# First attention of a two-layer MoE block: where the heads are spread for the score pass

**Profile.** How to read it: one execution, slowest core, us unless ns; L and a number is a source line. 1 busy time by engine, 2 the same in 40 slices (tenths; PEclk the granted TensorE clock), 3 DMA queues, 4 the chain that set the end, 5 groups by cost and what they waited for, 6 DMA issues and landing times. The chain is left out here.

```text
span 1733.6 us, 37703 instructions
## 1 busy us (share of the span) xinstructions
PE 1473.4 (85%) x12116; PEld 1306.1 (75%) x12116; DVE 1137.5 (66%) x2983; ACT 791.0 (46%) x1631; POOL 790.3 (46%) x915
## 2 busy tenths in 40 slices
PE   2529999999999996999994448882899999996999
PEld 2527777777777764999994446771899999996999
DVE  6357666666666662767664965551788888884777
ACT  3404555555555554666562435551444444441222
POOL 5133555555555552555553107775244444442110
PEclk9999999999999997999997559996899999998999
DMA  5974444434434423888883722221766676642231
GB/s 170 239 193 142 126 123 125 119 121 133 120 118 126 121 57 109 250 250 250 249 252 116 228 98 84 85 86 49 249 216 218 218 216 213 214 147 90 82 86 60
DMA packets 168491, 266.39 MB, mean 154 GB/s; under 512 B 20784, under 2 KB 123696, under 8 KB 168400
## 3 DMA queue, kind: packets, MB, share of 16 engines
q1 hardware_dynamic: 142528, 198.19, 38.6%
q0 software_dynamic: 25872, 67.05, 12.4%
HBM read 164.07 MB, written 74.87 MB: 138 GB/s over the span
## 5 line engine op out<-in xcount | busy, mean ns | idle before, releaser
L774 POOL DMA_INDIRECT rows_out<-experts_y,experts_target x282 | 289.6, 1027 | 332.4 <-DVE experts_y L726 181.1
L1184 DVE TENSOR_REDUCE att_maxima<-att_bank_s 128x2 f32<-128x512 f32 (+1 forms) x384 | 257.8, 688 | 155.2 <-PE att_bank_s L939 151.6
L803 POOL DMA_INDIRECT rows_in<-xn,routing_slot x256 | 246.9, 964 | 114.5 <-issue 64.1
L595 PE MATMUL experts_y_ps<-experts_pack,experts_hT 128*128 128x128 f32 x2256 | 274.6, 275 | 0.0
L595 PEld LDWEIGHTS experts_y_ps<-experts_pack,experts_hT 128*128 128x128 f32 x2256 | 264.3, 192 | 0.0
L584 PE MATMUL experts_hid_ps<-experts_x_high,experts_w_high 128*128 128x256 f32 x844 | 251.5, 298 | 0.0
L1127 ACT ACTIVATE att_probs_a<-att_bank_t 128x512 f32<-128x512 f32 x256 | 152.7, 598 | 194.4 <-PE att_bank_t L968 194.3
L584 PE MATMUL experts_hid_ps<-experts_x_low,experts_w_high 128*128 128x256 f32 x844 | 239.5, 284 | 0.0
L584 PE MATMUL experts_hid_ps<-experts_x_high,experts_w_low 128*128 128x256 f32 x844 | 239.5, 284 | 0.0
L936 PE MATMUL att_bank_s<-k_stack,q_member 96*128 96x256 f32 x1024 | 202.0, 301 | 9.6 <-DMA q_member<-stacks 9.2
L968 PE MATMUL att_bank_t<-q_member,k_stack 98*128 98x512 f32 x384 | 184.5, 483 | 1.7 <-ACT att_probs_a L1127 1.1
(11 more groups left out here) (174 smaller groups left out, 2895.7 us busy)
## 6 DMA issues: line engine op xcount, KB each, us to landing
experts_pack<-in_packs SPq DMA_DIRECT2D x70, 768.0 KB
experts_pack<-in_packs SPq DMA_DIRECT2D x71, 578.0 KB
experts_tok<-rows_in SPq DMA_DIRECT2D x141, 132.0 KB
stacks<-att_parts SPq DMA_DIRECT2D x64, 256.0 KB
k_stack<-stacks SPq DMA_DIRECT2D x32, 384.0 KB
q_member<-stacks SPq DMA_DIRECT2D x128, 96.0 KB
rows_in<-zero POOLq DMA_DIRECT2D x9, 1056.0 KB, 14.0
xn<-route_xn_now SPq DMA_DIRECT2D x16, 512.0 KB, 4.2
```

The costliest lines, as they stand in the source:

```text
L595: last = nc.tensor.matmul(y_ps[j % 2][:, s, :], hT[j % 2][:, c, s * P:(s + 1) * P], wp(j)[:, o + c * D:o + (c + 1) * D], start=(c == 0), s ...
L774: nc.gpsimd.indirect_dma_start(rows_out, at, y[j % NY][:, s, :], None).then_inc(y_out[j % NY], 16)
L803: nc.gpsimd.indirect_dma_start(rows, at, xn[:, t, :], None).then_inc(scattered, 16)
L1184: nc.vector.reduce_max(maxima[s % 2][:, t, members[0]:members[-1] + 1, g], bank_s[u % 3][:].rearrange("p (m k) -> p m k", m=len(members)), ...
```

**Old kernel.**

| | us |
|---|---|
| median of 3 runs | 1735.1 |
| profiled execution | 1735.23 |
| its span in the trace | 1733.6 |
| TensorE busy in the span | 1473.4 |
| VectorE busy | 1137.5 |
| ScalarE busy | 791.0 |
| GpSimd busy | 790.3 |

**Reference program.**

```python
x = L0_attn_encodings
xn = _layernorm(x, axis=-1)
x = x + _L0_attn_ref(xn, ...) + _L0_ffn_ref(xn, ...)
...
# _L0_attn_ref
qkv = (encodings @ attn_W + attn_b).reshape(b, n, H, 3 * HS).transpose(0, 2, 1, 3)
q, k, v = jnp.split(qkv, 3, axis=-1)
scores = jnp.einsum('bhki,bhqi->bhkq', k, q) / math.sqrt(HS)
scores = jnp.where(mask, scores, jnp.float32(NEG_INF))
prob = jax.nn.softmax(scores, axis=2)
combined = jnp.einsum('bhkq,bhkl->bhql', prob, v)
```

**Modification.** The score pass now takes dense queries as the weights and spreads the keys by member, so that one product of 512 columns makes a whole unit. The shifted pass still takes dense keys and spread queries. Both forms of both operands are loaded, each in a ring of two, and the stacks in HBM have a ring of three. The first layer's transposed tokens lie in HBM rather than in SBUF. The ones in the dense keys are set at the start of the attention.

```diff
-                    bank, keys = bank_s[u % 3], k_stack[s % KEYS]
-                    at = P + g * SEQ
-                    for i, m in enumerate(members):
-                        queries = q_member[s % QUERIES][0:S_ROWS, m, g, t * P:(t + 1) * P]
-                        if t == 1:
-                            into, moving = bank[:, i * SEQ:(i + 1) * SEQ], keys[0:S_ROWS, at:at + SEQ]
-                        elif i < HM - 1:
-                            into, moving = bank[:, i * P:(i + 2) * P], two_blocks(keys[0:S_ROWS, at:at + P], P + HG * SEQ - at)
-                        else:
-                            into, moving = bank[:, (i - 1) * P:(i + 1) * P], two_blocks(keys[0:S_ROWS, 0:P], at)
-                        nc.tensor.matmul(into, queries, moving, start=(i == 0), stop=False, skip_group_check=True)
+                    bank = bank_s[u % 3]
+                    nc.tensor.matmul(bank[:].rearrange("p (m k) -> p m k", m=len(members)), q_dense[s % 2][0:S_ROWS, g, t * P:(t + 1) * P],
+                                     k_member[s % 2][0:S_ROWS, members[0]:members[-1] + 1, g, 0:(t + 1) * P],
+                                     start=True, stop=False, skip_group_check=True)
...
                     if u == 0:
+                        pe.wait_ge(shift_in[s % 2], STACKED * (s // 2 + 1))
                         pe.wait_ge(max_in, 16 * s + 16)
...
-            def load_stacks(s):
-                sp.wait_ge(stored_parts, 64 * s + 64)
...
-                wait(sp, t_ready, UNITS * (s - QUERIES + 1))
-                sp.dma_start(keys, rows[1]).then_inc(stacks_in[s % 2], 16)
+            def load_stacks(s, dense, which, member, spread, semaphore):
+                rows = [stacks[s % 3, n, :, :, :].rearrange("(g r) c q -> (r c) g q", g=HG) for n in range(2)]
+                sp.dma_start(dense[0:S_ROWS, :, :].bitcast(F32), rows[which]).then_inc(semaphore, 16)
                 for m in range(HM):
                     own = slice(m * MEMBER_ROWS, (m + 1) * MEMBER_ROWS)
-                    sp.dma_start(q_member[s % QUERIES][own, m, :, :].bitcast(F32), rows[0][own, :, :]).then_inc(stacks_in[s % 2], 16)
+                    sp.dma_start(member[own, m, :, :].bitcast(F32), rows[spread][own, :, :]).then_inc(semaphore, 16)
+
+            def load_for_scores(s):
+                sp.wait_ge(stored_parts, 64 * s + 64)
+                wait(sp, s_ready, UNITS * (s - 1))
+                load_stacks(s, q_dense[s % 2], 0, k_member[s % 2], 1, score_in[s % 2])
+
+            def load_for_shifted(s):
+                wait(sp, t_ready, UNITS * (s - 1))
+                load_stacks(s, k_dense[s % 2], 1, q_member[s % 2], 0, shift_in[s % 2])
...
             sp.wait_ge(*zeroed)
+            sp.wait_ge(k_ones_set, 2)
...
-                if live(t): load_stacks(t)
+                if live(t): load_for_scores(t)
+                if live(t - 1): load_for_shifted(t - 1)
                 if live(a): store_parts(a)
...
+            for i in range(2):
+                nc.gpsimd.memset(k_dense[i][:].bitcast(F32), 1.0).then_inc(k_ones_set, 1)
             for i in range(2):
                 nc.gpsimd.memset(v_ones[i][:, :, :, HS + 1:32], 0.0)
...
+    xnT0 = nc.dram_tensor("xnT0", [P, TOKENS], F32, kind="Internal").ap()
+    stacks = nc.dram_tensor("stacks", [3, 2, H * HS, 3, SEQ], F32, kind="Internal").ap()
```

More of the change, by code:

```diff
@@ L24 @@
 S_ROWS, T_ROWS = HM * MEMBER_ROWS, HM * MEMBER_ROWS + 2
-QUERIES, KEYS = 3, 3
 XT = 4
@@ L808, in scatter_of, with causal_attention @@
     return scatter, wait_for_all
-def causal_attention(nc, x, xnT, const, const_bf, w_q, w_k, w_v, b_qk, b_v, w_out, b_out, stacks, q_member, k_stack,
+def causal_attention(nc, x, xnT, const, const_bf, w_q, w_k, w_v, b_qk, b_v, w_out, b_out, stacks, members,
                      zeroed, routing, scatter, scattered_all):
@@ L839, in causal_attention @@
         parts = sb("parts", [P, 2, 2, SEQ], F32R)
+        q_dense, k_dense = ([sb(f"{n}{i}", [P, HG, SEQ], F32R) for i in range(2)] for n in ("q_dense", "k_dense"))
+        k_member, q_member = members[0:2], members[2:4]
         v_ones = [sb(f"v_ones{i}", [P, 2, H, 32]) for i in range(2)]
@@ L863, in causal_attention @@
             sem(n) for n in ("qk_filled", "high_set", "halves", "stored_parts", "v_filled", "v_ready"))
-        stacks_in = [sem(f"stacks_in{i}") for i in range(2)]
+        score_in, shift_in = ([sem(f"{n}{i}") for i in range(2)] for n in ("score_in", "shift_in"))
         s_ready, max_ready, minus_ready, max_turned, max_kept, max_in = (
@@ L870, in causal_attention @@
             sem(n) for n in ("back_filled", "inv_ready", "otok_ready", "cols_filled", "cols_ready", "out_filled", "out_taken", "x_added"))
-        v_ones_set, b_wide_set, b_turned, b_all_set = (sem(n) for n in ("v_ones_set", "b_wide_set", "b_turned", "b_all_set"))
+        k_ones_set, v_ones_set, b_wide_set, b_turned, b_all_set = (sem(n) for n in ("k_ones_set", "v_ones_set", "b_wide_set", "b_turned", "b_all_set"))
         block = ctx.enter_context(nc.Block())
@@ L876, in wait @@
                 eng.wait_ge(semaphore, value)
-        def two_blocks(block, step):
-            row, rows = block.ap[0]
-            return bass.AP(block.tensor, block.offset, [[row, rows], [step, 2], [1, P]])
         UNITS = 3 * HG
@@ L923, in scores @@
                     if u == 0:
-                        pe.wait_ge(stacks_in[s % 2], STACKED * (s // 2 + 1))
+                        pe.wait_ge(score_in[s % 2], STACKED * (s // 2 + 1))
                     wait(pe, max_ready, UNITS * s + (u - 2))
-                    bank, keys = bank_s[u % 3], k_stack[s % KEYS]
-                    at = P + g * SEQ
-                    for i, m in enumerate(members):
-                        queries = q_member[s % QUERIES][0:S_ROWS, m, g, t * P:(t + 1) * P]
-                        if t == 1:
-                            into, moving = bank[:, i * SEQ:(i + 1) * SEQ], keys[0:S_ROWS, at:at + SEQ]
-                        elif i < HM - 1:
-                            into, moving = bank[:, i * P:(i + 2) * P], two_blocks(keys[0:S_ROWS, at:at + P], P + HG * SEQ - at)
-                        else:
-                            into, moving = bank[:, (i - 1) * P:(i + 1) * P], two_blocks(keys[0:S_ROWS, 0:P], at)
-                        nc.tensor.matmul(into, queries, moving, start=(i == 0), stop=False, skip_group_check=True)
+                    bank = bank_s[u % 3]
+                    nc.tensor.matmul(bank[:].rearrange("p (m k) -> p m k", m=len(members)), q_dense[s % 2][0:S_ROWS, g, t * P:(t + 1) * P],
+                                     k_member[s % 2][0:S_ROWS, members[0]:members[-1] + 1, g, 0:(t + 1) * P],
+                                     start=True, stop=False, skip_group_check=True)
                     bank = bank[:].rearrange("p (m k) -> p m k", m=len(members))
@@ L959, in shifted @@
                     if u == 0:
+                        pe.wait_ge(shift_in[s % 2], STACKED * (s // 2 + 1))
                         pe.wait_ge(max_in, 16 * s + 16)
                     wait(pe, exp_done, UNITS * s + (u - 1))
-                    keys, member = k_stack[s % KEYS], q_member[s % QUERIES]
-                    at = P + g * SEQ
+                    keys, member = k_dense[s % 2], q_member[s % 2]
                     if place < 2:
-                        keys, queries = keys[0:T_ROWS, at:at + P], member[0:T_ROWS, 2 * place:2 * place + 2, g, :]
+                        keys, queries = keys[0:T_ROWS, g, 0:P], member[0:T_ROWS, 2 * place:2 * place + 2, g, :]
                     else:
-                        keys, queries = keys[0:T_ROWS, at + P:at + SEQ], member[0:T_ROWS, :, g, P:2 * P]
+                        keys, queries = keys[0:T_ROWS, g, P:SEQ], member[0:T_ROWS, :, g, P:2 * P]
                     nc.tensor.matmul(bank_t[u % 2][:].rearrange("p (m q) -> p m q", m=2 if place < 2 else HM), keys, queries,
@@ L1066, in store_parts @@
                 for which, (one, two) in enumerate(((2, 0), (0, 1))):
-                    stored = stacks[s % 2, which, :, :, :]
+                    stored = stacks[s % 3, which, :, :, :]
                     sp.dma_start(stored[:, two:two + 2, :], parts[:, which, :, :].bitcast(F32)).then_inc(stored_parts, 16)
                     sp.dma_start(stored[:, one, :], parts[:, which, 0, :].bitcast(F32)).then_inc(stored_parts, 16)
-            def load_stacks(s):
-                sp.wait_ge(stored_parts, 64 * s + 64)
-                rows = [stacks[s % 2, which, :, :, :].rearrange("(g r) c q -> (r c) g q", g=HG) for which in range(2)]
-                keys = k_stack[s % KEYS][0:S_ROWS, P:P + HG * SEQ].bitcast(F32).rearrange("p (g q) -> p g q", g=HG)
-                wait(sp, t_ready, UNITS * (s - QUERIES + 1))
-                sp.dma_start(keys, rows[1]).then_inc(stacks_in[s % 2], 16)
+            def load_stacks(s, dense, which, member, spread, semaphore):
+                rows = [stacks[s % 3, n, :, :, :].rearrange("(g r) c q -> (r c) g q", g=HG) for n in range(2)]
```

(23 more changed lines are left out.)

**After the run.** Faster: a run takes 1.6% less time than it did.

The changed kernel takes 1706.89 us, the median of 3 runs (1706.7 to 1708.15), against 1735.1 us before: ratio 0.9841, 95% interval 0.9819 to 0.9864, or 28.2 us. The profiled execution has a span of 1706.5 us, 27.1 us less than before.

The account below looks back on a forecast made before the run. The prediction took TensorE to bound the first attention. From 1735 us it took off 31 us for the first-tile columns and added 2 us for the memsets, giving 1706 us, between 1692 and 1724.

Parts of the forecast that it names:

- The chance of 0.83 for faster: Whole kernel: forecast odds were 0.83 faster, 0.07 the same and 0.10 slower.
- TensorE bounds the stage, and the others follow: First attention, 200 to 300 us: TensorE busy 97.79 of 100 us at full clock; VectorE, at 66.69, idles on it.
- A first-tile unit saves 0.24 us, a second-tile unit nothing: Score products: one 512-column product replaces four or two of 256; four first-tile units save 0.96 us a sequence, second-tile none.
- 32 sequences, so 31 us: First attention: the 0.96 us saved a sequence, over 32 sequences, makes 31 us.
- About 2 us once at the start, for two memsets ahead of those of `v_ones`: Attention start: two 4 KB-a-partition memsets ahead of v_ones, which the first TensorE step waited for, add about 2 us once.
- The second set of loads, for the shifted pass, is hidden: Shifted pass: about 0.79 MB more a sequence, issued nearly a step before use, expected hidden.
- 16 points of DMA time: Queue q1, at 36.5% of the DMA engines for 31.84 MB: a sequence's extra load adds roughly 16%.
- The rival, both sets of loads one behind the other at 16.6 us a sequence: Attention loads: serial transfers of 16.6 us replace TensorE's 15.5 us as limit, time near 1745 us; chance of slower 0.10.

**Why the prediction was right.**

The main cause: the stage is bound by TensorE, and the change takes 512 padding columns off each of four units a sequence (a unit fills one bank of scores with its products, a mask product and a reduction; these four are those of the first query tile). With these columns gone the period, the time from one sequence to the next, fell from 16.51 to 15.54 us. The cause is shown in both directions: with the 512-column product of those units issued twice, and nothing else put back, the gain was gone (1731.0 us against 1730.91 us of the kernel before in the same runs, period 16.48 us); with the columns kept and every product split in two, the period moved only to 15.59 us.

The forecast was 1706 us, in 1692 to 1724, and 1706.89 us came. The mechanism was right. That the number came within 1 us is partly luck, as two of its terms were mis-sized and the rest made up for it: it was summed from 31 us won and 2 us lost, and measured were 27.8 us won in the stage's rounds, 1.9 us lost ahead of them, and 1.2 us won behind the stage, which makes 27.1 us in the profiled executions. The medians differ by 28.2 us, as the profiled execution of the changed kernel was the slowest of its three. The chance of 0.83 for faster fits only if every gain clear of the interval counts as faster; at a bound of 2% the forecast's own 1706 us, a ratio of 0.983, would count as the same. Its steps:

- *TensorE bounds the stage, and the others follow.* Right: it is busy 97.79 of 100 us before and after, at granted clock 1.00, and VectorE, ScalarE and GpSimd did the same work in the shorter period.
- *A first-tile unit saves 0.24 us, a second-tile unit nothing.* Right: the distance from the first product to the mask went from 0.48 to 0.25 us in the one and stayed at 0.24 us in the other. The period fell by 0.97 us where 0.96 was summed. One more such product cost 235 ns, and one more product of the same columns, with its weight load, 4 ns. The Trainium skill's page "TensorE: Matmul & The Clock Gate", section "Back-to-back issue gap", puts an isolated warm product of N columns at N / 2.4 ns and 2.5 ns more, or 215.7 ns for 512; for a stream of weight loads and products it gives about 131 ns for 512 columns. The 235 ns were measured in such a stream, with TensorE busy 97.79 of 100 us, so here the measurement decides: it is 9% above the isolated figure and far above that of a stream.
- *32 sequences, so 31 us.* Mis-sized: it measured 27.8 us. Of the 31 distances between output projections 27 fell by the full 0.97 us, 26.3 us together; the next two fell by 0.98 and 0.50 us, and the last two, 11.72 and 6.45 us, have no score pass left and did not move. That is 27.8 us. The score passes of the first few sequences come before the first output projection, where TensorE also waits for transfers (8.22 us for the first loads, 1.50 us for the maxima); what they save there does not show by itself.
- *About 2 us once at the start, for two memsets ahead of those of `v_ones` (the values with a column of ones).* Right as to the wait, mis-sized as to what it costs. The two memsets took 1.92 us, and the first projection waited for those of `v_ones` behind them. But counted from the stage's first load of tokens it came only 1.30 us later (3.43 against 2.13 us): without them it waits for the tokens' transfer instead. With the memsets moved behind those of `v_ones` it came 1.15 us earlier (2.28 us), and the time, a ratio of 0.9839 where the change has 0.9841, was no better by these intervals.
- *What stands ahead of the rounds, as a whole.* The first output projection is 1.86 us later (176.69 against 174.83 us), which looks like the 2 us forecast, but this is luck. The stage itself began 1.44 us later, though the routing's last conversion of slots ahead of it came at the same time (111.18 and 111.14 us). The stage began 3.88 us after that step, against 2.48 us before; but in the four variants of the changed kernel that were run it was 1.72 to 1.92 us, so the change alone does not bring this delay, and its cause is open. Within the stage 0.42 us are left, in which the memsets, a fall of the clock for some 3 us and what the first score passes save are not told apart. So 27.8 less 1.86 leaves 25.9 us at the first expert product (656.70 against 682.61 us). The other 1.2 us of the profiled difference came later in the program and was not followed; the runs of one kernel lie 1.1 to 1.5 us apart.
- *The second set of loads, for the shifted pass, is hidden.* Right as to the path, mis-sized as to the load. With those loads left out from the third sequence on the period was 15.55 us, the same. But the forecast added 16 points of DMA time, and the share went from 0.42 to 0.70; it was 0.46 without them, so they are worth 24 points. By queue, 31.84 MB took 36.5% and 48.80 MB took 65.0%, so each megabyte more took 1.68 points where those before took 1.15.
- *The rival, both sets of loads one behind the other at 16.6 us a sequence.* It fell: from 200 to 500 us TensorE shows no wait for loads, and the transfers of a period end within it. From 394.25 to 404.25 us the DMA share was between 0.85 and 1.05 in each stretch of 2 us, and in the next two 0.21 and 0.05. So some 4 us of 15.54 us were left. (Its sum, two loads of 6.25 us and some 4 us of stores, gives 16.5 us.)

**What to carry to other kernels.**

In a stage that one engine bounds, measure a step by distances between starts in its timeline: they add up to the period, and they showed which units saved 0.24 us and which saved nothing. Modelled busy times overlap and need not add up, though here they come near: TensorE's score products fell from 202.0 to 172.0 us of busy time in the profile's page, 30.0 us less, where the distances gave 27.8 us. Merging products paid here only for the columns it removed; the products and weight loads merged away were worth about 4 ns each. A gain a round counts for the rounds that the engine bounds: 27.8 us came of the 31 us that 32 rounds would give, and the last two distances, without a score pass, gave nothing. And count a shift from the start of its stage: of the 1.86 us by which the first output projection came later, 1.44 us had passed before the stage began.

**What was not expected of the hardware.**

The clock fell once in the filling steps of the changed kernel, where it stood at 1.00 before. Busy time in stretches of one microsecond, after:

```profile
147.00:148.00 1.00, 0.11 (x1) 0.00 (x0) 1.00 (x2) 0.00 (x0) 0.00 (x0) 1.00 0.41 113
148.00:149.00 1.00, 0.40 (x2) 0.31 (x2) 0.12 (x1) 0.00 (x0) 0.00 (x0) 0.90 0.41 88
149.00:150.00 1.00, 1.00 (x4) 0.57 (x3) 0.11 (x1) 0.60 (x1) 0.00 (x0) 0.50 1.02 340
150.00:151.00 1.00, 1.00 (x4) 0.74 (x3) 0.58 (x1) 0.60 (x1) 0.01 (x1) 0.50 0.95 183
151.00:152.00 1.00, 1.00 (x4) 0.60 (x2) 0.00 (x0) 0.00 (x0) 0.62 (x1) 0.50 0.94 240
152.00:153.00 1.00, 1.00 (x6) 0.52 (x5) 0.45 (x1) 0.69 (x2) 0.00 (x0) 0.89 0.98 199
```

And the products of the shifted pass in these steps, in TensorE's timeline:

```profile
148.60 0.59 PE L956 MATMUL att_bank_t<-member,att_k_dense 98*128 98x512 f32 x1 [1.50 <-DMA member<-att_max_rows]
149.51 0.78 PE L956 MATMUL att_bank_t<-member,att_k_dense 98*128 98x512 f32 x1
152.27 0.47 PE L956 MATMUL att_bank_t<-member,att_k_dense 98*128 98x512 f32 x1
```

TensorE waited 1.50 us for the small transfer of the row maxima (0.51 us in the kernel before), and soon after, until past 152 us, the granted clock was 0.50, the lower of its two levels, 1.2 of 2.4 GHz. A 512-column product then took 0.78 us, and 0.47 us after. By the rows the fall held back 1.7 us of full-speed time. The page "TensorE: Matmul & The Clock Gate" of the Trainium skill, in its section "What's actually happening", says that the throttled state is the default and that activity releases it, which fits a fall after a wait. But a wait alone does not explain it: with the products split in two TensorE waited 2.15 us for the same transfer and the clock stayed at 1.00. It fell to 0.53 in a 5 us stretch with the memsets moved (after a wait of 1.41 us for loads) and to 0.66 with the second loads left out (after 1.60 us for the maxima), and not with the products doubled (1.15 and 1.24 us). A stage that waits in its first steps can thus lose microseconds to the clock there, 1.7 us and 3.45 us in two of these kernels; what decides it was not tried.
